# Hyperbolic attention tiles: root additions and shifts issued per head instead of per tile

## The chip, the cores and the metric

One Trainium2 chip, 8 cores. Every core runs the same program on its own row of the batch, with no communication. The time is device microseconds of the slowest core. Engine names as in the profile: PE is TensorE, DVE is VectorE, ACT is ScalarE, POOL is GpSimd, SP is SyncE.

## The reference, cut to what matters

A transformer block on x of shape (8, 1024, 128): layer norm, attention with 16 heads of width 8, projection, layer norm, residual, then a feed-forward layer with ternary weights. Heads 0 to 5 are causal softmax attention, heads 10 to 15 the same with normalized queries and keys, and heads 6 to 9 are hyperbolic:

```python
def _hyp_attn(q, k, v, curv):
    eps = 1e-06
    tq = jnp.sqrt(1.0 / curv + jnp.sum(q * q, axis=-1, keepdims=True))
    tk = jnp.sqrt(1.0 / curv + jnp.sum(k * k, axis=-1, keepdims=True))
    inner = jnp.einsum('bhtd,bhsd->bhts', q, k) - tq * jnp.swapaxes(tk, -1, -2)
    arg = jnp.maximum(-curv * inner, 1.0 + 1e-07)
    dis = jnp.sqrt(1.0 / curv) * jnp.arccosh(arg)
    scores = 1.0 / (eps + dis) + _causal_bias(q.shape[-2], k.shape[-2], q.dtype)
    return jnp.einsum('bhts,bhsd->bhtd', jax.nn.softmax(scores, axis=-1), v)
```

## The kernel before, in words

A core holds the 1024 tokens as 8 blocks of 128. Scores are made with keys on the partitions and queries along the row. The queries are cut into two chunks of 512. A step is one block of keys against one chunk of queries: 4 steps for chunk 0 and 8 for chunk 1, so 12 steps (STEPS), and span(k) gives the first query and the width w of step k. A step that touches the diagonal is narrower: w is 512, 384, 256 or 128. All others have w = 512.

The 12 heads of ordinary attention go in three groups of four. Their scores are a matmul (L633, with a mask at L636), an exponential on ACT (L799, tile Pt) and a weighted sum of the values (L645, psO).

The four hyperbolic heads form one tile of 128 x (4 heads x w) float32 values for each step, up to 2048 elements per partition, in one of RR = 4 buffers of Rt. With u = arg - 1, a step k goes through these stages:

- hs: matmuls per head (L664), then DVE copies -u out of PSUM into Ut, which shows as early or Ut (L968)
- hv: DVE makes (u + 2) u in Rt with one scalar_tensor_tensor over the tile (L975)
- h_ln, h_root: ACT takes ln (L804) and exp of half of it (L808), which is the square root
- add_root: u is added to the root, one tensor_tensor over the tile (L462)
- h_cosh: ACT takes ln(1 + .) (L812)
- distance: scale by the curvature and add epsilon, one tensor_scalar per head (L466)
- h_lnd, h_inv: ACT takes ln (L816) and exp of minus it (L820), which is the inverse
- shift: the row maximum mB is subtracted, one tensor_tensor over the tile (L473); on diagonal steps POOL then masks (L1288)
- h_exp, h_pv: ACT's exponential (L827), and the weighted sum of the values (L645)

add_root, distance and shift run on POOL, except for the steps for which CHOICE has a 1, which run on DVE: add_root of step 10, distance of steps 7 and 10, shift of steps 10 and 11. So POOL has 11 additions, 10 groups of four multiplications and 10 shifts; DVE has 1, 2 and 2.

The row maxima come from separate score matmuls (L691, mask L694) and a DVE tensor_reduce (L1048, tile mx). Small steps on 128x16 or 128x8 tiles turn them into the shift: hm_u (L1055 to L1059), hm_dist (L1063), hm_split (L1068), mth (L1074 to L1080) for the hyperbolic heads, m_split (L1095 to L1104) for the others. The layer norms are DVE bn_stats (L943), bn_aggr (L947), a step on POOL (L1225, L1227) and DVE's tensor_scalar on 128x128 (L952, four for a piece of four blocks).

The order is written out by hand: ORDER is a list of stage names, and each engine walks through the same list and issues its part of each stage. An engine waits on semaphores in that order and never overtakes. PSUM scratch (psM) has two banks, which the stages take in turn. `held` waits and keeps the DMA issues of SP in order. A pass of POOL or DVE releases ACT by one increment of w_ready, h_dist or sub_done.

Of the kernel before, what the change touches and what calls it, by code (L numbers as in the profile page):

```python
# [11 lines left out]
ALU = mybir.AluOpType  # L12
# [7 lines left out]
HALF = T // 2  # L20
HB = NB // 2
HD = 8
N_STD, N_HYP, N_NORM = 6, 4, 6
# [41 lines left out]
def span(step):  # L65

    c, s = STEPS[step]
    t0 = max(HALF * c, P * s)
    return t0, HALF * (c + 1) - t0, P * s >= HALF * c
# [153 lines left out]
UNIT_AT = {u: i for i, u in enumerate(UNITS)}  # L223
# [26 lines left out]
def build(nc, x, wqkv, wproj, bproj, curv, w1, b1, w2, b2, consts, out):  # L250
    with ExitStack() as ctx:
        def sb(name, shape, dt=F32):
            return ctx.enter_context(nc.sbuf_tensor(name, shape, dt))
# [4 lines left out]
        def sem(name):  # L258
            return ctx.enter_context(nc.semaphore(name))
# [70 lines left out]
        mB = sb("mB", [P, N_HYP, HALF])  # L330


        Ut = [early[:, 0:G * HALF].rearrange("p (h t) -> p h t", h=G), sb("Ut", [P, G, HALF])]
# [91 lines left out]
        w_ready = {where: sem(f"w_ready_{where}") for where in ("pool", "vector")}  # L425
# [4 lines left out]
        sub_done = {where: sem(f"sub_done_{where}") for where in ("pool", "vector")}  # L430
# [16 lines left out]
        def place(what, k):  # L447
            return "vector" if ON_VECTOR[what][k] else "pool"
# [9 lines left out]

        def add_root(engine, k):

            pass_done_by = w_ready[place("add_root", k)]
            engine.tensor_tensor(tile(k), tile(k), Ut[k % 2][:, :, 0:span(k)[1]], ALU.add).then_inc(pass_done_by, 1)  # L462

        def distance(engine, k):
            for h in range(N_HYP):
# [3 lines left out]
        def shift(engine, k):  # L469

            t0, w, _ = span(k)
            c = STEPS[k][0]
            engine.tensor_tensor(tile(k), tile(k), mB[:, :, t0 - HALF * c:t0 - HALF * c + w], ALU.subtract  # L473
                                 ).then_inc(sub_done[place("shift", k)], 1)

        def tile(k):
            return Rt[:, k % RR, :, 0:span(k)[1]]
# [21 lines left out]
        def evacuated(e, u):  # L499
            e.wait_ge(misc_free[UNIT_AT[u] % 2], UNIT_AT[u] // 2 + 1)  # L500
# [110 lines left out]
        def _(e):  # L611
# [37 lines left out]
                last.then_inc(done, 1)  # L649

            def also_evacuated(u, v):
                if UNIT_AT[u] % 2 != UNIT_AT[v] % 2:
                    evacuated(e, v)

            def unit(u):
# [11 lines left out]
                elif what == "xT":  # L667
                    e.wait_ge(ln_out[f"a{u[1]}"], HB)
                    transposes(u, [xn[:, HB * u[1] + n, :] for n in range(HB)])
                elif what == "qkv":  # L670
                    also_evacuated(u, ("xT", u[1] // HB))
                    nc.tensor.matmul(misc(u)[:, 0:3 * C], xT[:, P * u[1]:P * u[1] + P], wq_sb[:, :],
                                     start=True, stop=True).then_inc(misc_full, 1)
# [29 lines left out]
                elif what == "mth":  # L703
                    e.wait_ge(hsp_ready, u[1] + 1)
                    transposes(u, [hsp[:, u[1], n, :, :].rearrange("p h k -> p (h k)") for n in range(HB)],
                               NPART * N_HYP, identb)
                elif what == "mb":
                    also_evacuated(u, ("mth", u[1]))
                    nc.tensor.matmul(misc(u), sel[:, u[2], :], hmT[:, u[1], :], start=True, stop=True).then_inc(misc_full, 1)
                elif what == "ot":  # L710
# [4 lines left out]
                elif what == "yT":  # L715

                    first, nb = PIECES[u[1]]
                    also_evacuated(u, [v for v in UNITS if v[0] == "ot" and v[2] <= first < v[2] + v[3]][-1])
                    transposes(u, [yn[:, first + n, :] for n in range(nb)])
                elif what == "proj":  # L720
# [33 lines left out]
            for u in STAGES:  # L754
                if u[0] in IN_BANKS:
                    unit(u)
                if u[0] == "fill":
                    _, n, hr = u
                    g, st = POSITIONS[n]
                    c = STEPS[st][0]  # L760
# [16 lines left out]
                if u[0] == "h_pv":  # L777
                    k = u[1]
# [137 lines left out]
        def _(e):  # L916
# [273 lines left out]
            for u in STAGES:  # L1190
                if u[0] == "h_root" and ON_VECTOR["add_root"][u[1]]:
                    e.wait_ge(r_ready, u[1] + 1)
                    add_root(nc.vector, u[1])
                if u[0] == "h_cosh" and ON_VECTOR["distance"][u[1]]:
                    e.wait_ge(h_cosh, u[1] + 1)
                    distance(nc.vector, u[1])
                if u[0] == "h_inv" and ON_VECTOR["shift"][u[1]]:
                    e.wait_ge(score_ready, u[1] + 1)
                    if STEPS[u[1]][1] == 0:
                        evacuated(e, ("mb", STEPS[u[1]][0], N_HYP - 1))  # L1200
                    shift(nc.vector, u[1])
                if u[0] in ("hs", "hv"):
                    hyperbolic_stage(u)
                if u[0] in ("a_stats", "a_norm", "qkv", "n_power", "n_scale", "split", "part"):
                    token_stage(u)
                if u[0] in ("max", "hm_u", "hm_dist", "hm_split", "m_split", "mts", "mth", "mb"):
                    maxima_stage(u)
                if u[0] in ("oev", "ot"):
                    output_stage(u)
                if u[0] in ("w_abs", "w_tot"):  # L1210
                    weight_stage(u)
                if u[0] in ("yT", "proj", "c_mid", "c_norm", "cT", "f1", "f2", "c_out"):
                    close_stage(u)
# [3 lines left out]
        def _(e):  # L1217
# [73 lines left out]
            for u in STAGES:  # L1291
                if u[0] == "h_root" and not ON_VECTOR["add_root"][u[1]]:
                    e.wait_ge(r_ready, u[1] + 1)
                    add_root(nc.gpsimd, u[1])
                if u[0] == "h_cosh" and not ON_VECTOR["distance"][u[1]]:
                    e.wait_ge(h_cosh, u[1] + 1)
                    distance(nc.gpsimd, u[1])
                if u[0] == "h_inv" and not ON_VECTOR["shift"][u[1]]:
                    e.wait_ge(score_ready, u[1] + 1)
                    if STEPS[u[1]][1] == 0:  # L1300

                        evacuated(e, ("mb", STEPS[u[1]][0], N_HYP - 1))
                        e.nop(nofuse=True)
                    shift(nc.gpsimd, u[1])
                if u[0] == "h_inv" and span(u[1])[2]:
                    diagonal(u[1])
                if u[0] == "w_tern":
                    ternary()
                stage(u)
# [33 lines left out]
```

## Time and profile before

| | |
|---|---|
| median of three runs | 282.23 us (282.17, 282.23, 283.98) |
| profiled execution: time, span of the slowest core | 281.55 us, 279.8 us |
| spans of cores 0 to 7 | 278.3, 279.6, 279.8, 269.2, 267.4, 278.0, 279.2, 267.5 us |
| busy: DVE, PE, ACT, POOL (core 2) | 223.7, 184.9, 180.2, 159.1 us |
| instructions: DVE, PE, ACT, POOL | 431, 1114, 190, 137 |
| costliest POOL groups | L473 x10: 40.0 us; L466 x40: 29.8 us; L462 x5 and x6: 20.4 and 18.7 us |

Busy time is from the start to the end of each instruction as the profiler recorded it. An instruction that has begun and then can't proceed counts as busy. Idle time is what lies before an instruction while it waits for a semaphore, and the profile names who gave it. The core of the profile page is the slowest, core 2. The time of the execution is 1.75 us more than that core's span.

### The profile page before, as it was taken

The page shows a single profiled execution, that of the slowest core. Times are in us where ns is not written, and L with a number is a line of the kernel's source. Part 1 is how long each engine was busy: PE and PEld are TensorE (multiplying, and loading weights), DVE is VectorE, ACT ScalarE, POOL GpSimd, SP SyncE. Part 2 cuts the span into 40 slices and gives each one's busy share as a digit, 9 for nine tenths or more (in the row PEclk, how much of TensorE's full clock was granted, in tenths as well). Part 3 has the DMA queues.
Part 4 walks back from the last instruction along what each step waited for, and adds up shares of the span by engine and source line. Part 5 has one row for each costly group of instructions (what it writes and reads, how often), then busy time and mean ns, then how long its engine had stood idle before and what let it go on. Part 6 is the DMA issues. An engine that isn't in the chain of part 4 may idle for free.

```text
span 279.8 us, 3618 instructions; the slowest of 8 cores (267.4 to 279.8 us)
## 1 busy us (share of the span) xinstructions
PE 184.9 (66%) x1114; PEld 82.6 (30%) x1114; DVE 223.7 (80%) x431; ACT 180.2 (64%) x190; POOL 159.1 (57%) x137
## 2 busy tenths in 40 slices
PE   0385223787479989578768406969485839896883
PEld 0232110432143432142321202223123314263562
DVE  3767842789988899989998998897887796767765
ACT  8433530558599999758799407878393934996141
POOL 9855279069685995845636891233353775136322
PEclk9998555559579999959967755889897977999789
DMA  5031446441004000000000000000000000000011
GB/s 146 30 97 15 123 126 214 132 124 59 0 3 144 28 1 0 2 0 2 2 0 0 1 0 2 0 1 0 2 1 1 3 0 0 0 2 0 1 40 38
DMA packets 6356, 9.39 MB, mean 34 GB/s; under 512 B 886, under 2 KB 5342, under 8 KB 5762
## 3 DMA queue, kind: packets, MB, share of 16 engines
q1 hardware_dynamic: 6338, 9.16, 11.4%
q8 instruction: 10, 0.16, 0.2%
q14 instruction: 8, 0.07, 0.1%
HBM read 6.82 MB, written 2.24 MB: 32 GB/s over the span
## 4 chain that ended last, share of the span: by engine, by line
DVE 45%; PE 29%; issue 8%; DMA 7%; SPq 4%; ACT 3%; POOL 3%; POOLq 0%; DVEq 0%; ACTq 0%
DVE mx L1048 11%; DVE Rt L975 7%; DVE Rt L466 6%; PE psM L691 6%; PE psS L633 5%; PE psO L645 5%; DMA KA<-k_parts 4%; PE psM L620 3%; PE psM L664 2%; DVE xn L952 2%; DMA x<-x 2%; DVE Ut L968 2%; DVE mm L1095 2%; DVE early L968 2%; DVE mres L1099 2%
## 5 line engine op out<-in xcount | busy, mean ns | idle before, releaser
L799 ACT ACTIVATE Pt<-psS 128x1024 f32<-128x1024 f32 (+2 forms) x60 | 55.0, 935 | 24.2 <-PE psS L636 12.7
L1048 DVE TENSOR_REDUCE mx<-psM 128x1 f32<-128x512 f32 (+4 forms) x96 | 59.6, 652 | 8.5 <-PE psM L694 4.7
L691 PE MATMUL psM<-KA,QA 128*128 128x512 bf16 (+3 forms) x120 | 43.3, 394 | 26.0 <-DVE mx L1048 10.9
L473 POOL TENSOR_TENSOR Rt<-Rt,mB 128x2048 f32<-128x2048 f32 (+3 forms) x10 | 40.0, 4012 | 22.6 <-ACT Rt L820 15.7
L633 PE MATMUL psS<-QA,KA 128*128 128x512 bf16 (+3 forms) x144 | 43.2, 376 | 1.5 <-ACT Pt L799 1.4
L466 POOL TENSOR_SCALAR Rt<-Rt,rcv 128x512 f32<-128x512 f32 (+3 forms) x40 | 29.8, 745 | 22.1 <-ACT Rt L812 19.6
L645 PE MATMUL psO<-Pt,V 128*32 128x512 f32 (+3 forms) x288 | 33.3, 533 | 1.5 <-ACT Pt L799 0.7
L462 POOL TENSOR_TENSOR Rt<-Rt,early 128x2048 f32<-128x2048 f32 (+1 forms) x5 | 20.4, 4085 | 24.2 <-ACT Rt L808 24.2
L664 PE MATMUL psM<-QA,KA 128*128 128x512 bf16 (+3 forms) x48 | 17.1, 409 | 24.8 <-DVE mx L1048 15.0
L804 ACT ACTIVATE Rt<-Rt 128x2048 f32<-128x2048 f32 (+3 forms) x12 | 17.8, 1480 | 21.1 <-DVE Rt L975 21.1
L691 PEld LDWEIGHTS psM<-KA,QA 128*128 128x128 bf16 x120 | 12.7, 107 | 60.5 <-DVE mx L1048 31.9
L816 ACT ACTIVATE Rt<-Rt 128x2048 f32<-128x2048 f32 (+3 forms) x12 | 17.8, 1481 | 13.2 <-DVE Rt L466 12.6
L462 POOL TENSOR_TENSOR Rt<-Rt,Ut 128x1536 f32<-128x1536 f32 (+2 forms) x6 | 18.7, 3115 | 11.2 <-ACT Rt L808 11.1
L968 DVE TENSOR_SCALAR early<-psM 128x512 f32<-128x512 f32 x20 | 13.3, 684 | 11.7 <-PE psM L664 11.5
L636 PE MATMUL psS<-kb,identb 128*128 128x128 bf16 x96 | 21.2, 246 | 0.0
L633 PEld LDWEIGHTS psS<-QA,KA 128*128 128x128 bf16 x144 | 15.4, 111 | 18.3 <-issue 8.7
L812 ACT ACTIVATE Rt<-Rt 128x2048 f32<-128x2048 f32 (+3 forms) x12 | 17.7, 1475 | 2.8 <-POOL Rt L462 2.8
L466 DVE TENSOR_SCALAR Rt<-Rt,rcv 128x512 f32<-128x512 f32 (+1 forms) x8 | 16.5, 2124 | 3.2 <-ACT Rt L812 3.2
L694 PE MATMUL psM<-kb,identb 128*128 128x128 bf16 x80 | 18.9, 258 | 0.0
L827 ACT ACTIVATE Rt<-Rt 128x2048 f32<-128x2048 f32 (+3 forms) x12 | 17.8, 1482 | 0.1
L808 ACT ACTIVATE Rt<-Rt 128x2048 f32<-128x2048 f32 (+3 forms) x12 | 17.7, 1479 | 0.0
L820 ACT ACTIVATE Rt<-Rt 128x2048 f32<-128x2048 f32 (+3 forms) x12 | 17.6, 1474 | 0.0
(146 smaller groups left out, 361.2 us busy)
## 6 DMA issues: line engine op xcount, KB each, us to landing
QA<-q_parts SPq DMA_DIRECT2D x12, 192.0 KB
KA<-k_parts SPq DMA_DIRECT2D x12, 192.0 KB
q_parts<-sp SPq DMA_DIRECT2D x2, 384.0 KB, 6.9
k_parts<-sp SPq DMA_DIRECT2D x2, 384.0 KB, 7.5
x<-x SPq DMA_DIRECT2D x2, 256.0 KB, 3.9
w_sb<-w SPq DMA_DIRECT2D x2, 256.0 KB, 2.8
Rt<-consts SPq DMA_DIRECT2D x1, 384.0 KB, 5.6
out<-x SPq DMA_DIRECT2D x1, 256.0 KB, 2.3
```

The costliest lines, as they stand in the source:

```text
L462: engine.tensor_tensor(tile(k), tile(k), Ut[k % 2][:, :, 0:span(k)[1]], ALU.add).then_inc(pass_done_by, 1)
L466: last = engine.tensor_scalar(tile(k)[:, h, :], tile(k)[:, h, :], rcv[:, h:h + 1], EPS_HYP, ALU.mult, ALU.add)
L473: engine.tensor_tensor(tile(k), tile(k), mB[:, :, t0 - HALF * c:t0 - HALF * c + w], ALU.subtract).then_inc(sub_done[place("shift", k)], 1)
L633: last = nc.tensor.matmul(o, keys(slot, s), queries(slot, t0, w), start=True, stop=not diag, skip_group_check=True)
L636: last = nc.tensor.matmul(o[:, 0:P], identb, mask_kq, start=False, stop=True, skip_group_check=True)
L645: last = nc.tensor.matmul(psO[32 * h:32 * h + 32, int(g == HYP_GROUP), o:o + w], V[:, s, VW * (G * g + h):VW * (G * g + h) + 32], tile[:, ...
L664: last = nc.tensor.matmul(misc(u)[:, w * h:w * h + w], keys(slot, STEPS[k][1]), queries(slot, t0, w), start=True, stop=True, skip_group_ch ...
L691: last = nc.tensor.matmul(o, queries(s, P * tb, P), KA[:, kh, s, 0:kn], start=True, stop=not diag, skip_group_check=True)
L799: nc.scalar.activation(Pt[:, n % PR, hr[0]:hr[1], 0:w], scores_of(i, hr[1] - hr[0], w), ACT.Exp).then_inc(s_free[i % 2], 1)
L968: nc.vector.tensor_scalar(Ut[k % 2][:, h0:h0 + nh, 0:w], misc(u)[:, 0:nh * w].rearrange("p (h t) -> p h t", h=nh), -1.0, ARG_MIN, ALU.mult ...
L975: nc.vector.scalar_tensor_tensor(Rt[:, k % RR, :, 0:w], u_t, 2.0, u_t, ALU.add, ALU.mult).then_inc(v2_ready, 1)
L1048: nc.vector.tensor_reduce(mx[:, kh, i0:i0 + ns, tb], misc(u)[:, 0:ns * kn].rearrange("p (s k) -> p s k", s=ns), AX.X, ALU.max).then_inc(fr ...
```

## The change

Two helpers, add_root and shift, issue one tensor_tensor for each of the four heads, on w elements (at most 512), in place of one for the tile of 4 x w (at most 2048). The engine for each step stays the same, and so do the operands in all. The last of the four carries the increment that the single one carried. On POOL this concerns 11 + 10 passes, on DVE 1 + 2. In `also_evacuated` an assertion is added, which is evaluated while the program is built and emits no instruction.

```diff
         def add_root(engine, k):
 
-            pass_done_by = w_ready[place("add_root", k)]
-            engine.tensor_tensor(tile(k), tile(k), Ut[k % 2][:, :, 0:span(k)[1]], ALU.add).then_inc(pass_done_by, 1)
+            for h in range(N_HYP):
+                own = tile(k)[:, h, :]
+                last = engine.tensor_tensor(own, own, Ut[k % 2][:, h, 0:span(k)[1]], ALU.add)
+            last.then_inc(w_ready[place("add_root", k)], 1)
...
             t0, w, _ = span(k)
             c = STEPS[k][0]
-            engine.tensor_tensor(tile(k), tile(k), mB[:, :, t0 - HALF * c:t0 - HALF * c + w], ALU.subtract
-                                 ).then_inc(sub_done[place("shift", k)], 1)
+            for h in range(N_HYP):
+                own = tile(k)[:, h, :]
+                last = engine.tensor_tensor(own, own, mB[:, h, t0 - HALF * c:t0 - HALF * c + w], ALU.subtract)
+            last.then_inc(sub_done[place("shift", k)], 1)
...
             def also_evacuated(u, v):
+                assert UNIT_AT[v] < UNIT_AT[u]
                 if UNIT_AT[u] % 2 != UNIT_AT[v] % 2:
                     evacuated(e, v)
```

## Rows read from the trace of the kernel before

**Rows 1.** Spans of the cores, with the mean granted TensorE clock.

```profile
core 2: 279.8 us, clock 0.809
core 3: 269.2 us, clock 0.818
```

**Rows 2.** Chain that ended last on core 2, by engine, from the page.

```profile
DVE 45%; PE 29%; issue 8%; DMA 7%; SPq 4%; ACT 3%; POOL 3%; POOLq 0%; DVEq 0%; ACTq 0%
```

**Rows 3.** Timeline, core 2, DVE and POOL from 155 us: start, us, engine, operation.

```profile
155.36 14.33 DVE L466 TENSOR_SCALAR Rt<-Rt,rcv 128x512 f32<-128x512 f32 x4
155.36 4.67 DVE L466 TENSOR_SCALAR Rt<-Rt,rcv 128x512 f32<-128x512 f32 x1
155.24 4.51 POOL L473 TENSOR_TENSOR Rt<-Rt,mB 128x2048 f32<-128x2048 f32 x1 [3.41 <-DVE mB L1088]
159.71 4.67 POOL L473 TENSOR_TENSOR Rt<-Rt,mB 128x2048 f32<-128x2048 f32 x1
```

**Rows 4.** Timeline, core 3, the same instructions.

```profile
157.05 1.66 DVE L466 TENSOR_SCALAR Rt<-Rt,rcv 128x512 f32<-128x512 f32 x4
156.94 6.16 POOL L473 TENSOR_TENSOR Rt<-Rt,mB 128x2048 f32<-128x2048 f32 x1 [3.91 <-DVE mB L1088]
```

**Rows 5.** Waits of ACT, core 2: us in total, times, longest.

```profile
ACT Rt L816 <- DVE Rt L466: 12.6, 1, 12.6
...
ACT Rt L812 <- POOL Rt L462: 2.8, 1, 2.8
```

**Rows 6.** Timeline of DVE, core 2: long instructions beside POOL's passes.

```profile
71.50 2.26 DVE L1057 TENSOR_SCALAR hm<-hm 128x16 f32<-128x16 f32 x1
...
114.11 4.19 DVE L1095 TENSOR_TENSOR mm<-mx 128x16 f32<-128x16 f32 x1
...
136.58 2.16 DVE L1055 TENSOR_TENSOR hm<-mx 128x16 f32<-128x16 f32 x1
...
182.26 4.26 DVE L975 SCALAR_TENSOR_TENSOR Rt<-early 128x2048 f32<-128x2048 f32 x1
...
194.54 5.21 DVE L975 SCALAR_TENSOR_TENSOR Rt<-Ut 128x1536 f32<-128x1536 f32 x1
...
208.80 3.27 DVE L1099 SCALAR_TENSOR_TENSOR mres<-mm,msp 128x16 f32<-128x16 f32 x1
...
223.70 5.63 DVE L952 TENSOR_SCALAR xn<-x,mv_c,rstd_c 128x128 f32<-128x128 f32 x4 [0.24 <-POOL rstd_c L1227]
...
234.68 3.77 DVE L975 SCALAR_TENSOR_TENSOR Rt<-early 128x1024 f32<-128x1024 f32 x1
```

**Rows 7.** Timeline of DVE, core 2: such instructions with no POOL pass ahead.

```profile
62.22 1.76 DVE L975 SCALAR_TENSOR_TENSOR Rt<-Ut 128x1536 f32<-128x1536 f32 x1
...
100.68 2.28 DVE L975 SCALAR_TENSOR_TENSOR Rt<-early 128x2048 f32<-128x2048 f32 x1
...
138.77 0.17 DVE L1057 TENSOR_SCALAR hm<-hm 128x16 f32<-128x16 f32 x1
```

**Rows 8.** Timeline, core 2, DVE and POOL from 218 us.

```profile
218.61 1.57 DVE L952 TENSOR_SCALAR xn<-xn,mv_c,rstd_c 128x128 f32<-128x128 f32 x4
218.12 3.16 POOL L466 TENSOR_SCALAR Rt<-Rt,rcv 128x384 f32<-128x384 f32 x4 [0.29 <-ACT Rt L812]
```

**Rows 9.** Timeline of POOL, core 2: passes of two sizes and per-head multiplications.

```profile
79.31 1.30 POOL L462 TENSOR_TENSOR Rt<-Rt,Ut 128x512 f32<-128x512 f32 x1 [0.28 <-ACT Rt L808]
...
134.18 4.52 POOL L462 TENSOR_TENSOR Rt<-Rt,early 128x2048 f32<-128x2048 f32 x1 [4.04 <-ACT Rt L808]
142.58 2.99 POOL L466 TENSOR_SCALAR Rt<-Rt,rcv 128x512 f32<-128x512 f32 x4 [3.88 <-ACT Rt L812]
```

**Rows 10.** Idle time in front of L462, then of L473, core 2: us, times.

```profile
  ACT Rt L808: 35.9, 9
...
  ACT Rt L820: 16.2, 3
  DVE mB L1088: 6.8, 2
```

## The prediction

> **What bounds the kernel now.** I began with the spans of the cores, because the time is that of the slowest. They fall into two groups, cores 0, 1, 2, 5 and 6 and cores 3, 4 and 7 (the table above); core 2 with 279.8 us stands for the one, core 3 with 269.2 us for the other, and their granted clocks of 0.809 and 0.818 don't explain ten microseconds [rows 1]. Something splits eight cores with equal work into two groups. The chain that ended last gives the engine: VectorE holds 45% of it, TensorE 29%, GpSimd only 3% [rows 2]. Next I went through VectorE's timeline and looked for instructions much longer than others of their size. The largest is a group of four multiplications of 128x512: 14.33 us on core 2, where the same four took 1.66 us on core 3 [rows 3, 4]. Taken one at a time on core 2, the first lasts 4.67 us, and it ends 0.28 us after the GpSimd addition of 128x2048 beside it (155.24 + 4.51 = 159.75; 155.36 + 4.67 = 160.03). Before the next one starts, GpSimd has begun another such pass [rows 3]. On core 3 the two starts are as close, but there VectorE went through and GpSimd's pass took 6.16 us, 1.65 more than its 4.51 [rows 3, 4]. So the two engines shut each other out for a whole instruction at a time, whichever gets in first. This explains the two groups of cores: the group costs 12.7 us more on core 2, and core 2 ends 10.6 us later. ScalarE names the same wait, 12.6 us in one piece [rows 5].
>
> With that pattern in hand the other overlong instructions of core 2 are read as waits, each with a GpSimd pass of L462 or L473 running beside it. They are in [rows 6], and the same operations free of a pass are in [rows 7]. The difference is 2.1 us for L1057; 4.0 for L1095; 2.0 for L1055; 2.0 and 3.45 for two L975; 3.1 for L1099; 4.1 for the four L952 (5.63 against 1.57 beside short GpSimd instructions, [rows 8]); 2.55 for the last L975, taking 1.2 for its 128x1024 by the step of 0.52 us per 512 elements between 2.28 and 1.76 [rows 7]. Together 23.3 us, and with the group of four 36 us of VectorE's 223.7.
>
> The Trainium skill describes this as an exclusive lock on a shared pair of SBUF ports, held for a whole instruction ("SBUF — State Buffer", section "Who interferes with whom"). It adds that whoever issues first has it. On the recorded starts, core 3 differs: GpSimd's is 0.11 us earlier and VectorE went through [rows 4].
>
> **The change, part by part.** An assertion is added too; it emits nothing. No wait, DMA, buffer or place in a queue moves. The increment stays on the last of each four instructions, so nobody is released earlier than the end of the pass.
>
> *More instructions on GpSimd.* 21 passes there (11 of L462, 10 of L473) become four instructions each, 63 more. A pass of 2048 elements takes 4.52 us and one of 512 takes 1.30 [rows 9]. From 512 to 2048 that is 3.22 us for 1536 elements, 1.07 per 512, so an instruction carries 1.30 - 1.07 = 0.23 us that doesn't shrink. Three more of it are 0.7 us a pass as an upper end. The lower end is 0.4, since neighbours on an engine overlap a little: four multiplications come to 2.99 us in a row [rows 9], and I know nothing nearer for additions. I take 0.55. 21 x 0.55 = 11.6 us more GpSimd work. What hides it: GpSimd stood idle 35.9 us before L462 and 23.0 us before L473 [rows 10], and ScalarE, which uses what it writes, waited for L462 once, 2.8 us [rows 5]. Were that cover gone, all 11.6 us would be paid. I put 1.5 us on the path: three passes at which ScalarE is next.
>
> The Trainium skill advises VectorE authors to minimize the number of operations ("VectorE: DVE Perf Modes", section "Rules for kernel authors"). By that advice alone this change only adds cost, and the sum would end above 281.55 by up to the 11.6 us just worked out, 293.2; of this, rival (c) below is the form that this kernel could take, and the fixed part in [rows 9] agrees that there is such a cost.
>
> *More instructions on VectorE.* One addition and two shifts lie there. The fixed part, from 0.52 us per 512 [rows 7], is 2.28 - 4 x 0.52 = 0.20 us; nine more are 1.8 us at most, and 0.5 to 1.8 with overlap. They are near the end, where little else covers them. I take 1.0.
>
> *Shorter blocks.* After the change a VectorE instruction meets a GpSimd slice of 0.23 + 1.07 = 1.3 us at most instead of a pass of 4.5. What that saves depends on whether the next VectorE instruction meets the next slice. One long instruction waits once; a run of short ones may wait at every slice. The nearest case is L466 of GpSimd, which is in slices already: four L952 of VectorE beside four slices took 1.57 us in all, and GpSimd's four 3.16 [rows 8]. They alternate, but not one for one.
>
> The group of four (14.33 us): if each waits for one slice, 4 x 1.3 = 5.2 us plus its last 0.4, 5.6; if it goes through as on core 3, 1.66 [rows 4]. I take 4.5, nearer to strict alternation, because core 2 shows that for these very instructions. Gain 9.8 us, between 8.7 and 12.7. All of it is on the path: ScalarE waited for just this group, and core 3 keeps the difference to its end.
>
> The three long L975: each waits for the rest of one slice, about 0.6 us on the mean. Waits of 2.0, 3.45 and 2.55 shrink to 0.6, 0.55 and 0.55: gains 1.4, 2.9 and 2.0, total 6.3. L1057: its own wait falls from 2.1 to about 0.4, but L1059 behind it now meets a slice too, 0.7: gain 1.0. L1095 is the first of five small steps, of which three read two float tiles: 4.0 becomes three waits of at most 0.6 to 0.8, and the two small waits that stood behind it vanish: gain 2.3. L1055 starts half a pass late, with two steps behind it that each meet a slice: gain 0. L1099, with L1104 behind it: 1.6. The four L952: 4.1 becomes up to four waits of about 0.9: gain 0.5. Sum of these 11.7 us. How much reaches the end I judge from the chain, in which VectorE has 45% and TensorE 29% [rows 2]: where VectorE comes earlier, TensorE or ScalarE is sometimes next. I take 55%, 6.4 us, with 0 and 85% (10) as ends.
>
> **Sum.** 281.55 (the profiled execution) - 9.8 - 6.4 + 1.5 + 1.0 = 267.9. A second route starts from the slowest core that has no stall, core 3: 269.2 us of span, and 1.8 between span and time (281.55 - 279.8), is 271.0; its group of four becomes 2.8 longer (4.5 - 1.66), the other waits give 6.4, the costs are 2.5: 269.9. The middle is 268.9. The median of the three runs lies 0.7 above the profiled one, which I hold for scatter, and I say **269 us**.
>
> **Rivals.** *(a) The waits are only cut up.* GpSimd takes the ports between any two VectorE instructions, and every short run of them pays the whole pass in pieces, while a gain at an L975 is hidden by TensorE. Then only the group of four gives something, 8.7: 281.55 - 8.7 + 2.5 = 275.4. For it: the strict alternation of [rows 3]. Against: [rows 8], and L975 is one instruction that can wait only once.
>
> *(b) VectorE goes through as on core 3 at most places,* and nearly all gains reach the end: 281.55 - 12.7 - 10 + 1.5 = 260.4. For it: [rows 4]. Against: TensorE's share of the chain.
>
> *(c) Slower: GpSimd becomes what ScalarE waits for.* Its 11.6 us come on top, and VectorE's instructions of [rows 3, 6] now go ahead of slices that they used to stand behind: 2.28 + 1.76 + 1.2 for L975 and 1.66 for the group, 6.9 us. If all 18.5 us reach the end, against the 8.7 of the group, the time is 281.55 + 9.8 = 291.4. It decides from the point at which the added 18.5 us exceed the idle time of GpSimd in front of these passes, 58.9 us [rows 10], taken pass by pass; only the passes without idle time (the second of [rows 3] is one) are exposed.
>
> *(d) The change doesn't do what I think:* GpSimd keeps the ports over a back-to-back row of its instructions, so that VectorE waits for all twelve slices. The group then grows by 3 x 0.55 and the rest stays: 281.55 + 1.7 + 2.5 = 285.7. Against it: on core 2 VectorE finished one multiplication between every two passes, although GpSimd's next was ready [rows 3].
>
> **Chances.** Forecast (264 to 273) 0.58; (a) 0.18; (b) 0.12; (c) 0.06; (d) 0.06. A change of under 1% (2.8 us) can't be told from none here. Faster by over 1%: forecast, (a), (b), 0.88; within 1%: the mild halves of (c) and (d), 0.05; slower 0.07. The range goes from 261, near (b), to 276.5, above (a), and leaves out (c), (d) and half of (b).
>
> **What the profile after will show.** VectorE's four L466 near 155 us take 2 to 6 us on every core, and the spans of the eight cores lie within about 4 us instead of 12. L975 of 2048 elements nowhere exceeds 3.6 us. VectorE's busy time falls by 15 to 25 us from 223.7, though it gets nine more instructions; GpSimd's rises by about 10 from 159.1, in 63 more. A split pass of 2048 takes about 5.1 us where nothing interferes. Small float steps (L1057, L1059, L1099, L1104) appear with waits of 0.3 to 1.1 each. ScalarE's waits for GpSimd stay under 6 us in total. I am wrong if those waits grow beyond 10 us, if a slice costs more than 1.5 us alone, or if the L466 group stays over 8 us.

## The result, and the profile after

The changed kernel takes 266.1 us (median of four runs, 264.57 to 266.57), against 282.2 us; the ratio is 0.9412, with a 95% interval of 0.937 to 0.9454. The prediction was 269, with a range of 261 to 276.5. Executions in which the cores of one die show a lower granted clock and a longer span are left out of every median below, which leaves two executions for root additions alone and two for the kernel in which the shift of step 7 waits. Beside the kernels of the experiments, the kernel before took 282.8 us, and their ratios are to that.

The profiled execution took 266.44 us. Its slowest core is core 7. The busy line of its page, then the chain by engine (before: [rows 2]):

```profile
PE 184.4 (70%) x1114; PEld 83.0 (31%) x1114; DVE 206.6 (78%) x440; ACT 180.4 (68%) x190; POOL 172.1 (65%) x200
...
DVE 34%; PE 27%; POOL 13%; issue 10%; DMA 7%; SPq 4%; ACT 4%; POOLq 0%; DVEq 0%; ACTq 0%
```

VectorE has nine instructions more and 17.1 us less busy time. GpSimd has 63 more and 13.0 us more. The cores are still far apart, now 255.4 to 264.7 us, and other cores than before are the slowest:

```profile
core 2: 255.4 us, clock 0.846
core 3: 263.8 us, clock 0.840
...
core 7: 264.7 us, clock 0.832
```

VectorE's timeline on core 7, and one row of core 0's, show both halves of this. The first two rows answer to [rows 3, 6]:

```profile
155.35 1.65 DVE L468 TENSOR_SCALAR Rt<-Rt,rcv 128x512 f32<-128x512 f32 x4
169.42 9.33 DVE L980 SCALAR_TENSOR_TENSOR Rt<-early 128x2048 f32<-128x2048 f32 x1
...
186.81 2.19 DVE L980 SCALAR_TENSOR_TENSOR Rt<-Ut 128x1536 f32<-128x1536 f32 x1
...
209.96 4.96 DVE L957 TENSOR_SCALAR xn<-x,mv_c,rstd_c 128x128 f32<-128x128 f32 x4 [0.24 <-POOL rstd_c L1232]
```

```profile
168.08 3.21 DVE L980 SCALAR_TENSOR_TENSOR Rt<-early 128x2048 f32<-128x2048 f32 x1
```

The group of four that took 14.33 us takes 1.65, on all eight cores. The L975 (now L980) of 128x1536 went from 5.21 to 2.19. But the one of 128x2048 (4.26 in [rows 6]) takes 9.33 us on cores 3, 6 and 7. Its own work is 2.28 [rows 7], so it waited 7 us; on core 0, with nearly the same start relative to a slice (0.22 us behind it on core 7, 0.24 on core 0), it waited 0.9. GpSimd runs a row of sixteen slices there:

```profile
155.25 21.35 POOL L477 TENSOR_TENSOR Rt<-Rt,mB 128x512 f32<-128x512 f32 x16 [3.41 <-issue]
...
170.42 1.27 POOL L477 TENSOR_TENSOR Rt<-Rt,mB 128x512 f32<-128x512 f32 x1
171.66 1.26 POOL L477 TENSOR_TENSOR Rt<-Rt,mB 128x512 f32<-128x512 f32 x1
```

That is core 7. A slice ends at 170.45 and the next one is recorded from 170.42, while VectorE has been at the door since 169.42. Five slices that begin after that go ahead of it, and it gets in when the row ends, at 176.6.

### The profile page after: what moved, and what is told of

Read it like the earlier page. It is cut to its first block, busy times and chain, and to the rows that moved or that the text cites. A ratio compares the mean times of both kernels' runs of the same rounds, so it can differ in the third digit from the quotient of the medians.

```text
span 264.7 us, 3690 instructions; the slowest of 8 cores (255.4 to 264.7 us)
## 1 busy us (share of the span) xinstructions
PE 184.4 (70%) x1114; PEld 83.0 (31%) x1114; DVE 206.6 (78%) x440; ACT 180.4 (68%) x190; POOL 172.1 (65%) x200
## 4 chain that ended last, share of the span: by engine, by line
DVE 34%; PE 27%; POOL 13%; issue 10%; DMA 7%; SPq 4%; ACT 4%; POOLq 0%; DVEq 0%; ACTq 0%
DVE mx L1053 9%; POOL Rt L477 7%; DVE Rt L980 6%; PE psO L649 5%; PE psM L696 4%; DMA KA<-k_parts 4%; PE psM L624 4%; PE psS L637 3%; DVE xn L957 3%; PE psM L752 3%; PE psM L677 2%; POOL Rt L463 2%; DMA x<-x 2%; PE psM L743 2%; DVE Ut L973 2%
## 5 line engine op out<-in xcount | busy, mean ns | idle before, releaser
L696 PE MATMUL psM<-KA,QA 128*128 128x512 bf16 (+3 forms) x120 | 41.1, 374 | 26.9 <-DVE mx L1053 16.3
L477 POOL TENSOR_TENSOR Rt<-Rt,mB 128x512 f32<-128x512 f32 (+3 forms) x40 | 45.0, 1155 | 10.5 <-issue 6.6
L637 PE MATMUL psS<-QA,KA 128*128 128x512 bf16 (+3 forms) x144 | 42.6, 372 | 1.8 <-ACT Pt L804 1.7
L463 POOL TENSOR_TENSOR Rt<-Rt,early 128x512 f32<-128x512 f32 (+1 forms) x20 | 24.1, 1235 | 21.9 <-ACT Rt L813 21.9
L468 POOL TENSOR_SCALAR Rt<-Rt,rcv 128x512 f32<-128x512 f32 (+3 forms) x40 | 28.6, 715 | 13.0 <-ACT Rt L817 10.3
L696 PEld LDWEIGHTS psM<-KA,QA 128*128 128x128 bf16 x120 | 12.1, 102 | 60.5 <-DVE mx L1053 36.0
L463 POOL TENSOR_TENSOR Rt<-Rt,Ut 128x384 f32<-128x384 f32 (+2 forms) x24 | 21.3, 917 | 8.1 <-ACT Rt L813 7.9
L669 PE MATMUL psM<-QA,KA 128*128 128x512 bf16 (+3 forms) x48 | 16.4, 390 | 11.7 <-issue 8.5
L980 DVE SCALAR_TENSOR_TENSOR Rt<-early 128x2048 f32<-128x2048 f32 (+1 forms) x6 | 19.1, 3190 | 0.0
L699 PE MATMUL psM<-kb,identb 128*128 128x128 bf16 x80 | 17.6, 244 | 0.0
```

Of the source, the lines that this page charges most:

```text
L463: last = engine.tensor_tensor(own, own, Ut[k % 2][:, h, 0:span(k)[1]], ALU.add)
L468: last = engine.tensor_scalar(tile(k)[:, h, :], tile(k)[:, h, :], rcv[:, h:h + 1], EPS_HYP, ALU.mult, ALU.add)
L477: last = engine.tensor_tensor(own, own, mB[:, h, t0 - HALF * c:t0 - HALF * c + w], ALU.subtract)
L637: last = nc.tensor.matmul(o, keys(slot, s), queries(slot, t0, w), start=True, stop=not diag, skip_group_check=True)
L696: last = nc.tensor.matmul(o, queries(s, P * tb, P), KA[:, kh, s, 0:kn], start=True, stop=not diag, skip_group_check=True)
L980: nc.vector.scalar_tensor_tensor(Rt[:, k % RR, :, 0:w], u_t, 2.0, u_t, ALU.add, ALU.mult).then_inc(v2_ready, 1)
```

## The experiments

Theory: the two engines shut each other out for one instruction at a time, and the stall of the group of four is the main part. Rivals: the gain is spread evenly over the collisions, or comes from more boundaries and not from shorter waits. "Root additions alone" and so on name the kernels below.

**Which half of the change.** In three kernels only one helper, or one part of one, has the per-head form. With `n` heads per instruction:

```diff
+            n = 1 if k in (4, 5, 6) else N_HYP
+            for h in range(0, N_HYP, n):
+                own = tile(k)[:, h:h + n, :]
+                last = engine.tensor_tensor(own, own, mB[:, h:h + n, t0 - HALF * c:t0 - HALF * c + w], ALU.subtract)
+            last.then_inc(sub_done[place("shift", k)], 1)
```

*Shifts alone.*

> Only the shifts are issued per head, the root additions stay whole. If the main loss before was VectorE's group of four multiplications standing behind three whole shift passes near 155 us, this alone brings that group to 2 to 6 us on every core and the time to 268 to 272 us. If the gain is spread evenly over all collisions, the shifts (10 of 21 passes) give about half of the 16 us, 274 us.

Measured: 275.4 us, ratio 0.9734 (0.9688 to 0.978).

*Root additions alone.*

> Only the root additions are issued per head. The three whole shift passes near 155 us stay, so most cores keep the group of 14.3 us; gains only at the collisions with root additions (4.0, 3.45, 3.1, 2.1 us of waiting before), about half of which reach the end: 275 to 279 us. If the root additions were the main part: below 272.

Measured: 260.4 us, ratio 0.9205 (0.9178 to 0.9232). This half alone beats the whole change; I had expected 275 to 279.

*Shifts of steps 4 to 6 alone* (the diff above).

> Only the shifts of steps 4, 5 and 6 are issued per head, nine instructions more than before in all. If one stall makes most of the gain, this gives 9 to 13 of the 16 us: 269 to 273 us. If the gain is spread over all collisions: 278 to 281.

Measured: 275.9 us, ratio 0.9753 (0.9729 to 0.9776); 6.9 us less, under the 9 that I asked for. The group took 5.6 us on four cores and 1.65 on the other four, and on one of these, core 1, the L975 of step 8 took 8.9 us behind the slices.

The traces say why. First VectorE's group with shifts alone (core 1), then GpSimd and VectorE with root additions alone (core 4), at the same place:

```profile
156.35 5.64 DVE L466 TENSOR_SCALAR Rt<-Rt,rcv 128x512 f32<-128x512 f32 x4
```

```profile
152.71 6.15 POOL L475 TENSOR_TENSOR Rt<-Rt,mB 128x2048 f32<-128x2048 f32 x1 [3.49 <-issue]
152.83 1.65 DVE L468 TENSOR_SCALAR Rt<-Rt,rcv 128x512 f32<-128x512 f32 x4
```

With shifts per head and GpSimd first, each of the four multiplications waits for one slice, 5.64 us in all: the strict alternation of my upper bound (5.6). With root additions per head the shifts are whole passes of 2048, yet VectorE goes first on all eight cores and the stall is gone. So the shifts' per-head form is not what removed it in the changed kernel. The 275.4 us of shifts alone do not price the group, though: in each of its four executions one core ends 3.3 to 5.3 us after the next. In the profiled one that is core 2 (273.5 us), whose group took 1.65 us, and which was already 4.3 us behind core 1 near 120 us. What delayed it there stays open.

The traces also show a pattern in who comes first. With whole passes, core 2 lost and core 3 won [rows 3, 4]; ScalarE's L820 behind the L812 that releases this group starts at

```profile
155.23 1.90 ACT L820 ACTIVATE Rt<-Rt 128x2048 f32<-128x2048 f32 x1
```

on core 2, 0.01 us before GpSimd's pass, and at

```profile
156.44 1.90 ACT L820 ACTIVATE Rt<-Rt 128x2048 f32<-128x2048 f32 x1
```

on core 3, 0.50 before it. So it is on the cores of before, of the changed kernel and of the three kernels above: VectorE won where ScalarE was 0.43 us or more ahead, and lost where it was level (with pairs, below, also where it was 0.13 to 0.15 us ahead). (The kernel with the changed order of step 7, below, has cores that don't fit this.) With root additions per head it is ahead on every core. I take it that the multiplication can be made ready early only if its release is already there; this is an inference from the order of events and was not tested by itself.

*The passes on VectorE alone.*

> Only the three passes that run on VectorE are issued per head, GpSimd's stay whole. Pure cost of more VectorE instructions near the end: 0.5 to 1.8 us, so 282.5 to 284 us. If the per-head form helped on VectorE too, by letting GpSimd in between: 280 to 282.

Measured: 282.7 us, ratio 0.9998 (0.9976 to 1.0019). No difference from the kernel before, where I had put 1.0 us on the path.

**How large a slice.** Two heads per instruction, and two instructions per head.

> Two heads per instruction, up to 1024 elements (2.34 us each on GpSimd). If what counts is how long one GpSimd instruction keeps VectorE out, the result lies between: the group of four near 155 us takes 4 to 10 us where GpSimd is first, each single wait is up to 2.3 us: 268 to 275 us. If only the number of instruction boundaries counted beyond the first, it would equal the per-head form, 266.

Measured: 274.3 us, ratio 0.9697 (0.9644 to 0.975).

> Eight instructions per pass, up to 256 elements (0.75 us each). Waits halve again, but each pass of GpSimd costs four more fixed parts of 0.2 us, 17 us in all against the change's 13. If waiting still dominates: 263 to 266 us. If the fixed parts and lost races dominate: 267 to 271 us.

Measured: 267.3 us, ratio 0.946 (0.9423 to 0.9498). The group with pairs (core 2), then the L975 of step 8 with eighths (core 7):

```profile
157.02 9.96 DVE L469 TENSOR_SCALAR Rt<-Rt,rcv 128x512 f32<-128x512 f32 x4
```

```profile
172.71 9.80 DVE L983 SCALAR_TENSOR_TENSOR Rt<-early 128x2048 f32<-128x2048 f32 x1
```

Where GpSimd is first, a multiplication of the group takes 4.7 us against a pass of 4.5, 9.96/4 = 2.5 against a slice of 2.36 and 5.64/4 = 1.41 against one of 1.27. The length of one GpSimd instruction sets the wait. This holds for the short multiplications only. With eighths the long L983 waited 7.5 us on core 7 behind slices of 0.72, and took 8.9 to 10.1 us on all eight cores, so more boundaries didn't let it in. The time with eighths can't be told from that of the change (0.946 against 0.9412, with intervals that overlap).

**Who goes first, forced.** The kernel before, with the order changed from `mts1 h_cosh h_inv` to `h_cosh mts1 h_inv` in the line of step 7.

> The kernel before with whole passes; one exchange in the written order lets VectorE issue the four multiplications of step 7 ahead of the copy L1109, some 0.35 us earlier, so that they are ahead of GpSimd's shift at 155 us. If the two groups of cores before differ by who comes first there, all cores now look like cores 3, 4 and 7: group 1.7 us on all cores, slowest span 268 to 270, time 269 to 272 us. If the stall has another cause: 281 to 283.

Measured: 284.4 us, ratio 1.0078 (1.0042 to 1.0115). The edit did not do what it was for, and so can't test the theory. VectorE reached the group no earlier where it still had to wait for ScalarE (six cores), and where it did (cores 0 and 1) it won the first multiplication and lost the others. The group took 14.3 to 14.4 us on all eight cores. On core 0:

```profile
154.90 0.48 DVE L466 TENSOR_SCALAR Rt<-Rt,rcv 128x512 f32<-128x512 f32 x1
155.12 4.62 POOL L473 TENSOR_TENSOR Rt<-Rt,mB 128x2048 f32<-128x2048 f32 x1 [3.91 <-DVE mB L1088]
155.29 4.73 DVE L466 TENSOR_SCALAR Rt<-Rt,rcv 128x512 f32<-128x512 f32 x1
```

The next kernel is the kernel before with a wait that forces the order:

```diff
+                    if u[1] == 4:
+                        pass_done(e, h_dist, "distance", 7)
                     shift(nc.gpsimd, u[1])
```

> The kernel before with whole passes, and one wait added: GpSimd's shift of step 4 waits until VectorE's four multiplications of step 7 are done. VectorE then always goes first at 155 us, as on cores 3, 4 and 7 of the kernel before. If that stall is worth what the two groups of cores differ by, the group takes 1.7 us on all cores, the slowest span is 268 to 270 and the time 269 to 272 us, some 12 below before and 7 above root additions split alone. If the stall is off the path of the slowest core: above 278.

Measured: 271.4 us, ratio 0.9597 (0.9546 to 0.9647). The time is as expected; root additions alone lie 11 us below it, and not 7. On core 1:

```profile
157.76 1.65 DVE L466 TENSOR_SCALAR Rt<-Rt,rcv 128x512 f32<-128x512 f32 x4
171.61 3.58 DVE L975 SCALAR_TENSOR_TENSOR Rt<-early 128x2048 f32<-128x2048 f32 x1
182.22 5.26 DVE L975 SCALAR_TENSOR_TENSOR Rt<-Ut 128x1536 f32<-128x1536 f32 x1
```

All instructions of the computation are those of before. One wait on the right side of one race gives 4%, 11.4 us. The step from here to root additions alone, 271.4 to 260.4, is what the collisions with root additions are worth besides: 11 us.

**Where the rest of the gain lies.** The same wait, with the per-head form only for root additions and shifts of steps 8 and 9.

> The kernel before with the wait of the group-first kernel, and per-head form only for root additions and shifts of steps 8 and 9 (four passes, twelve instructions more). If most of the rest of the gain comes from the stretch after 177 us, this gives 262 to 265 us. If the early collisions (steps 0 to 7, 114 and 135 us) matter as much: 266 to 269.

Measured: 259.7 us, ratio 0.9191 (0.9153 to 0.9228), better than the 262 to 265 that I gave. From the 271.4 of the wait alone, four passes bring 11.7 us. The earlier collisions are worth little at the end: with all root additions per head (the best version, below) the time is 2.1 us lower still.

**The long instruction behind the row of slices.** Two kernels change the changed kernel there. In one, GpSimd waits for each slice before it issues the next:

```diff
+        def pause(engine, done):
+            if engine is nc.gpsimd:
+                slices_done[0] += 1
+                done.then_inc(slice_done, 1)
+                engine.wait_ge(slice_done, slices_done[0])
```

> The changed kernel, and GpSimd waits after each slice of a pass until it is complete before it issues the next (about 0.08 us of gap). If VectorE's 9.3 us for one L980 on three cores is GpSimd's next slice winning the race at each boundary because it is already queued, the gap lets VectorE in: L980 at most 3.7 us on all cores, spans within 5 us, time 260 to 263 us. If the gap doesn't decide the race: 266 to 269, with the 9.3 us still there.

Measured: 263.9 us, ratio 0.9346 (0.930 to 0.9393). On core 7:

```profile
168.14 1.29 POOL L487 TENSOR_TENSOR Rt<-Rt,mB 128x512 f32<-128x512 f32 x1
...
169.13 2.45 DVE L992 SCALAR_TENSOR_TENSOR Rt<-early 128x2048 f32<-128x2048 f32 x1
...
169.50 3.19 POOL L487 TENSOR_TENSOR Rt<-Rt,mB 128x512 f32<-128x512 f32 x1
```

There is a gap of 0.07 us (169.43 to 169.50) and VectorE gets in; L992 takes 2.3 to 2.45 us on all eight cores. That the gap did it is not shown: here VectorE came 0.99 to 1.12 us after the start of a slice on every core, and in the changed kernel the two cores on which it came 0.61 and 1.14 us after one got in at the next boundary without a gap. The six cores of the changed kernel on which it came 0.22 to 0.24 us after one are those that split, three and three. The time is above the 260 to 263 expected, and its interval overlaps that of the change.

In the other, GpSimd's shift of step 7 waits for hv of step 8 (`if u[1] == 7: e.wait_ge(v2_ready, 9)`):

> The changed kernel, and GpSimd's shift of step 7 waits for VectorE's L980 of step 8, which took 9.3 us on three cores behind the slices of that shift. If this lost race is what the changed kernel has lost against root additions alone (266.1 against 262.9), it goes away: L980 at most 3.6 us on all cores, spans within 5 us, time 261 to 264. If the loss is the shifts' added fixed cost instead: 265 to 267.

Measured: 260.4 us (260.96 and 259.78), without an interval; just under the 261 to 264 expected. The spans lie between 255.4 and 259.2 us. L980 takes 2.3 to 4.4 us; on two cores it is over the 3.6 that I gave, since it still meets the end of step 6's slices:

```profile
169.23 4.43 DVE L980 SCALAR_TENSOR_TENSOR Rt<-early 128x2048 f32<-128x2048 f32 x1
```

**The best version.** Root additions per head for all steps, shifts per head for steps 8 and 9 only.

> Root additions per head, and of the shifts only those of steps 8 and 9, which stand in front of L952's four (5.6 us) and of two L975 (3.8 and 1.1 us) near 200 and 210 us; the sixteen slices in a row at 155 to 175 us stay four whole passes. Expected: a gain of 0.5 to 2.5 us on root additions alone (262.9): 260.5 to 262.5 us, and no L975 above 4 us. If the shifts' slices cost more than they free: 263 to 265.

Measured: 257.6 us, ratio 0.9103 (0.9057 to 0.9149), better than expected. It beats the changed kernel by 8.5 us with 24 shift slices fewer on GpSimd (176 instructions against 200). Cores 252.0 to 256.4 us. On core 1:

```profile
167.63 3.58 DVE L980 SCALAR_TENSOR_TENSOR Rt<-early 128x2048 f32<-128x2048 f32 x1
178.25 1.99 DVE L980 SCALAR_TENSOR_TENSOR Rt<-Ut 128x1536 f32<-128x1536 f32 x1
...
201.36 4.96 DVE L957 TENSOR_SCALAR xn<-x,mv_c,rstd_c 128x128 f32<-128x128 f32 x4 [0.24 <-POOL rstd_c L1232]
211.67 1.32 DVE L980 SCALAR_TENSOR_TENSOR Rt<-early 128x1024 f32<-128x1024 f32 x1
```

## Why the prediction held, and where its steps did not

**What bounds the kernel.** Held for the slowest cores. The stall of the group of four splits the cores, and forcing its order alone gives 11.4 us, close to the 10.6 by which cores 2 and 3 differed.

**The group of four.** The result was right for another reason. I priced it as shorter waits behind GpSimd (4.5 us, gain 9.8). It took 1.65 on every core, gain 12.7, because VectorE came first, and root additions alone do that with whole shift passes. Where it did come second, with shifts alone, my bound of 5.6 met the measured 5.64.

**The other collisions.** The 55% that I let reach the end was wrong: I gave 6.4 us, and the wait alone to root additions alone gives 11.0, to the four late passes 11.7. The failed step is the argument from the shares of the chain. It took TensorE as the engine that hides a gain of VectorE, but TensorE waited for VectorE and then ran slower as well. The rows of core 4, before and then with root additions alone:

```profile
192.97 3.19 DVE L1095 TENSOR_TENSOR mm<-mx 128x16 f32<-128x16 f32 x1
197.26 0.59 PE L620 MATMUL psM<-identb,msp 128*12 128x128 bf16 x4 [3.62 <-DVE msp L1104]
197.78 2.08 PE L725 MATMUL psM<-wp_sb,xT 128*128 128x128 f32 x8
201.17 1.02 ACT L799 ACTIVATE Pt<-psS 128x1024 f32<-128x1024 f32 x1 [5.91 <-PE psS L636]
```

```profile
186.52 0.40 DVE L1097 TENSOR_TENSOR mm<-mx 128x16 f32<-128x16 f32 x1
189.02 0.38 PE L622 MATMUL psM<-identb,msp 128*12 128x128 bf16 x4 [1.83 <-DVE msp L1106]
189.33 1.16 PE L727 MATMUL psM<-wp_sb,xT 128*128 128x128 f32 x8
191.19 1.02 ACT L801 ACTIVATE Pt<-psS 128x1024 f32<-128x1024 f32 x1 [0.86 <-PE psS L638]
```

L1095 stands behind a whole root addition, TensorE waits 3.62 us for the last of the five steps, and its granted clock from 197.0 to 203.6 us is 0.50, the lower level of 1.2 GHz; the same eight matmuls take 2.08 us. With root additions per head the wait is 1.83 us, the granted clock from 189.0 to 193.5 us is 1.00 (2.4 GHz), and they take 1.16. So more came back at the end than VectorE's own waits. From the end of the group to the end of the span on core 7, with the wait alone and then with the four late passes (length; busy time of PE, PEld, DVE, ACT and POOL with their instructions; granted clock; DMA share and GB/s):

```profile
155.60:265.50 109.90, 81.38 (x519) 39.69 (x517) 83.52 (x177) 70.58 (x78) 59.90 (x49) 0.87 0.02 6
```

```profile
155.64:256.20 100.56, 79.48 (x519) 38.30 (x517) 76.26 (x177) 70.57 (x78) 63.55 (x61) 0.89 0.02 6
```

VectorE is busy for 7.3 us less, and the stretch is 9.3 us shorter. No run changes the clock by itself, so how much of the 2 us between them is the clock's stays open.

The five steps from L1095 (now L1100) went wrong in their small way too. I gave 2.3 us. From the start of the first to the end of the last they took 5.8 us before and 5.0 after (114.38 to 119.43), since each of the first four met a slice. Two of them (L1102 and L1107) I had taken to be free, because they don't read two float tiles:

```profile
115.48 1.22 DVE L1102 TENSOR_SCALAR msp<-mm 128x16 bf16<-128x16 f32 x1
116.73 1.18 DVE L1104 SCALAR_TENSOR_TENSOR mres<-mm,msp 128x16 f32<-128x16 f32 x1
117.94 1.20 DVE L1107 CAST msp<-mres 128x16 bf16<-128x16 f32 x1
```

**"L975 waits for the rest of one slice."** Failed on three cores of the profiled run, which set its time: 9.33 us where I said 3.6 at most. This is rival (d) at one place: the back-to-back row keeps VectorE out. I had held against (d) that VectorE got in between every two passes [rows 3]; that was a short multiplication, and the long instruction lost the same race at five boundaries. With the order forced there the time is 5.7 us lower; with pauses it is 2.2 us lower, which is not clear of the noise. The group gave 1.6 us more than I said and the other collisions some 5 more; this loss takes back 5.7, so that 269 stood so close to 266.1 is partly luck.

**More instructions.** A split pass of 2048 takes

```profile
114.13 4.95 POOL L463 TENSOR_TENSOR Rt<-Rt,Ut 128x512 f32<-128x512 f32 x4 [0.47 <-ACT Rt L813]
```

4.95 us against 4.52 [rows 9]: 0.43 more, where I took 0.55. On VectorE the cost on the path was none (0.9998), not 1.0 us. ScalarE's waits for GpSimd came to 7.5 us on core 7, above the 6 that I set, and below the 10 at which I would have been wrong:

```profile
ACT Rt L817 <- POOL Rt L463: 3.7, 2, 3.2
...
ACT Rt L832 <- POOL Rt L477: 2.2, 2, 1.5
```

(the rest, 1.2 and 0.4, is behind L1293 and L468). Rival (c) never came near, though GpSimd's share of the chain rose from 3% to 13%. Rival (b)'s 260.4 is what root additions alone reach.

**The spans within 4 us.** Failed for the changed kernel (9.3 us apart); true with root additions alone (3.1 us) and with the shift of step 7 held back in the changed kernel (3.8).

## What to carry to other kernels

When VectorE shows an instruction many times its size, look at what GpSimd runs beside it: the wait is mostly one GpSimd instruction long, and more than the wait can come back at the end, since TensorE and ScalarE wait with it. Shorten GpSimd's instructions where a long VectorE instruction meets a single pass, but not where it meets a long row of them; there force the order. Compare the cores, too: a race that some cores win and others lose gives both outcomes in one profile, and the time of the kernel before was that of the losers.

## What the runs showed of the hardware

- Who gets in at the boundary of two queued GpSimd instructions depends on more than who waits. Short VectorE instructions (multiplications of 128x512, steps on 128x16) got in at every boundary; one scalar_tensor_tensor of 128x2048 was passed over at five boundaries, 1.24 us apart, on three cores, and at nine to eleven, 0.69 us apart, on all eight with eighths, yet got in at the first one on the other five cores of the changed kernel. What decides stays open: on cores 7 and 0 VectorE came 0.22 and 0.24 us after the start of a slice, with opposite outcomes. Where it came 0.5 to 1.0 us after the start of a slice of 128x512, it was never passed over in any of these kernels; length alone doesn't decide either, since with shifts alone the same instruction got in at the first boundary on seven cores.
- Steps on 128x16 that write bf16 from one float tile are kept out as well (1.2 us each). In the trace of before they took 0.20 us each at 118.33 and 119.12 us, beside GpSimd's multiplications, which had hidden it.
- TensorE's granted clock was lower where its wait for VectorE was longer. With whole root additions, before and with the forced group, TensorE waited 3.6 to 3.9 us for L1104 near 200 us on all 16 cores, and the granted clock in the 4 us from L725 on was 0.50 to 0.64. With root additions alone and in the best version the wait was 1.8 us, and the clock there was 1.00 on 10 of 16 cores and 0.57 to 0.64 on the other six.
- The Trainium skill's statement that whoever issues first has the ports ("SBUF — State Buffer", section "Who interferes with whom") explains the waits of one instruction's length. Read literally it would also let in an instruction that had been waiting for a microsecond when the next slice began; the trace of core 7 shows the opposite (VectorE from 169.42, the slices from 170.42 and 171.66 ahead of it), and the measurement decides here.
